# Layer 1 of a four-layer graph network: attention applied ahead of W, logits as row sums on VectorE, all queues in a new order

**Profiler page.** How to read it: one execution, slowest core, us unless ns; L and a number is a source line. 1 busy time by engine, 2 the same in 40 slices (tenths; PEclk the granted TensorE clock), 3 DMA queues, 4 the chain that set the end, 5 groups by cost and what they waited for, 6 DMA issues and landing times.

```text
span 298.1 us, 7304 instructions; the slowest of 8 cores (296.3 to 298.1 us)
## 1 busy us (share of the span) xinstructions
PE 291.0 (98%) x2433; PEld 269.8 (91%) x2433; DVE 244.1 (82%) x905; ACT 193.0 (65%) x630; POOL 72.5 (24%) x98
## 2 busy tenths in 40 slices
PE   8999899999999999999999999999999999999995
PEld 3698799999999999989999999999999999989895
DVE  2699899999989998898998626898997868648994
ACT  1546865789757884794659662955865785428671
POOL 2101112324461043023413041613120334400001
PEclk9999999999999999999999999999999999999999
DMA  5955451200010000020000000100000001100002
GB/s 138 287 160 146 62 166 35 56 18 20 0 40 0 2 18 3 4 70 2 18 3 36 2 0 2 54 2 0 8 31 2 0 2 38 36 2 0 2 3 71
DMA packets 14895, 11.49 MB, mean 39 GB/s; under 512 B 2949, under 2 KB 13962, under 8 KB 14858
## 3 DMA queue, kind: packets, MB, share of 16 engines
q1 hardware_dynamic: 14858, 11.03, 13.2%
HBM read 8.93 MB, written 2.10 MB: 37 GB/s over the span
## 4 chain that ended last, share of the span: by engine, by line
PE 87%; DVE 5%; DMA 3%; ACT 1%; issue 1%; POOL 1%; SPq 1%; DVEq 0%; ACTq 0%
PE ps L1561 77%; PE ps L1864 5%; PE ps L1575 3%; DMA x<-x 3%; POOL rstd L365 1%; DVE stats L943 1%; DVE hn L956 1%; PE ps L1732 1%; PE ps L1693 1%; ACT area_a L664 1%; PE ps L1671 1%; DVE ot_lo L1165 0%; DVE h_lo L967 0%; SPq L266 0%; DVE edge L1015 0%
## 5 line engine op out<-in xcount | busy, mean ns | idle before, releaser
L365 POOL TENSOR_TENSOR rstd<-veps,expo 128x2 f32<-128x2 f32 x32 | 25.3, 791 | 107.7 <-DVE veps L951 107.6
L664 ACT ACTIVATE area_a<-ps,row_max 128x128 f32<-128x128 f32 x128 | 45.5, 404 | 8.4 <-DVE row_max L1143 8.4
L1143 DVE CUSTOM_DVE_ANT_0 ps<-penalty,ps 128x128 f32<-128x128 f32 x128 | 32.4, 325 | 2.0 <-PE ps L1561 2.0
L664 ACT ACTIVATION_READ_ACCUMULATOR area_a<-ps,row_max 128x1 f32 x128 | 31.1, 244 | 0.0
L943 DVE BATCH_NORM_STATS2 stats<-x 128x6 f32<-128x256 f32 x64 | 23.8, 413 | 4.5 <-DMA x<-x 4.3
L1561 PE MATMUL ps<-k_lo,h_hi 128*128 128x256 f32 (+1 forms) x96 | 27.0, 292 | 0.1
L404 POOL TENSOR_TENSOR x_biased<-x,bias_rows 128x512 f32<-128x512 f32 x8 | 10.6, 1323 | 63.7 <-DVE x L1174 48.4
L1561 PE MATMUL ps<-k_hi,h_hi 128*128 128x256 f32 (+1 forms) x96 | 26.1, 282 | 0.0
L1160 DVE TENSOR_TENSOR area_b<-ps,bias_T 128x512 f32<-128x512 f32 x32 | 21.3, 683 | 3.9 <-PE ps L1864 3.7
L1561 PE MATMUL ps<-k_hi,h_lo 128*128 128x256 f32 (+1 forms) x96 | 24.2, 294 | 0.0
L1153 DVE TENSOR_TENSOR area_a<-area_a,inv_exps 128x512 f32<-128x512 f32 x32 | 22.0, 690 | 0.3
(11 more groups left out here) (167 smaller groups left out, 929.5 us busy)
## 6 DMA issues: line engine op xcount, KB each, us to landing
x<-x SPq DMA_DIRECT2D x8, 256.0 KB, 3.6
out_x<-x SPq DMA_DIRECT2D x8, 256.0 KB, 2.2
area_a<-l_wqkv SPq DMA_DIRECT2D x3, 512.0 KB, 7.2
adj_ij<-adj SPq DMA_DIRECT2D x8, 128.0 KB, 5.5
adj_ji<-adj_t SPq DMA_DIRECT2D x8, 128.0 KB, 2.3
area_b<-l_wk SPq DMA_DIRECT2D x3, 256.0 KB, 7.3
area_c<-l_w SPq DMA_DIRECT2D x2, 256.0 KB, 8.5
area_c<-l_wout SPq DMA_DIRECT2D x1, 512.0 KB, 7.4
```

The lines of the kernel that those rows point to most:

```text
L365: gp.tensor_tensor(rstd[k][n % 2][:, :], veps[k][n % 2][:, :], expo[:, :], ALU.pow).then_inc(sem[f"rstd{k}"], 1)
L664: e = act.activation(half(exps, q)[:, i, :], bank(f"dots{q}", n)[:, i * N:(i + 1) * N], ACT.Exp, bias=half(row_max, q)[:, i:i + 1], scale= ...
L1143: last = dve.tensor_tensor_reduce(out=scores, in0=penalty[n % 2][:, q // 2, :], in1=scores, scale=1.0, scalar=CAP, op0=ALU.add, op1=ALU.mi ...
```

**Starting point.**

| | before |
|---|---|
| time, median of 3 runs | 299.8 us (299.55 to 300.05) |
| the profiled execution | 299.88 us, slowest span 298.1 us |
| TensorE (PE) busy | 291.0 us (98%), 2433 matmuls |
| weight loads (PEld) busy | 269.8 us (91%) |
| VectorE (DVE) busy | 244.1 us (82%), 905 instructions |
| ScalarE (ACT) busy | 193.0 us (65%) |
| GpSimd (POOL) busy | 72.5 us (24%) |
| chain that ended last | PE 87%, DVE 5%, DMA 3% |
| granted TensorE clock | 0.999 to 1.000 on all cores |

**Computes.**

```python
h = jnp.maximum(_layernorm(x, axis=-1), 0.0)          # in front of each layer
x = x + layer(h, adj)                                 # residual, four layers

def L1(hidden_state, adj, W, a):                      # the layer that changes
    Wh = jnp.einsum('bsi,io->bso', hidden_state, W)   # [128, 128, 256]
    Wh1 = Wh @ a[:OUT_F, :]
    Wh2 = Wh @ a[OUT_F:, :]
    e = leaky_relu(Wh1 + jnp.swapaxes(Wh2, 1, 2), 0.2)
    attention = softmax(where(adj > 0.5, e, -9e15), axis=1)
    return elu(jnp.einsum('bst,bto->bso', attention, Wh))
```

**Patch.** In layer 1 the attention is multiplied with h1 first and the product (z1) with W afterwards. ScalarE now normalizes x1 and applies the ReLU in one activation with a shift that VectorE computes; there is no transposition of h1 and no split of it, and z1 is split instead. The two logits of a node are row sums of h1 times W.a, four `tensor_tensor_reduce` of 128 x 256 for each pair on VectorE, with W.a held as rows on all partitions (`att1_rows`, made once by eight matmul passes of 256 columns in place of the eight of two columns). W for this layer is 256 columns wide instead of 258. Twelve dummy matmuls run at the start, one after the second transposition step, eight single ones between pairs 1 and 4, one at the very end (22 in all, 23 before). The order of the DMA, GpSimd, ScalarE, VectorE and TensorE queues is new, and so is the table of PSUM banks.

```diff
-    WARM_UP = 13
+    WARM_UP = 12
...
-        h1_hi = sb("h1_hi", [P, C, G, N], f32r)
-        h1_lo = sb("h1_lo", [P, C, G, N], f32r)
+        hn1 = slots("hn1", 2, [P, G, D])
+        product = sb("product", [P, G, 2, D])
+        z1_hi = sb("z1_hi", [P, C, G * N], f32r)
+        z1_lo = sb("z1_lo", [P, C, G * N], f32r)
+        att1_rows = sb("att1_rows", [P, 2, D])
...
-            def attention1_hi():
-                act.wait_ge(sem["att1_cols"], 1)
-                copy(hi["w1"][:, :, D:EXT], bank("att1", 1)[:, 0:2 * C].rearrange("p (c n) -> p c n", c=C)).then_inc(sem["att1_cols"], 1)
+            def attention1_rows():
+                act.wait_ge(*upto("ATT1", 1))
+                copy(att1_rows[:, :, :], bank("att1", 1)).then_inc(sem["att1_rows"], 1)
...
-            def f_h1(n):
-                again(act, "WH", n, 1)
-                act.wait_ge(*upto("T_h1", n))
-                act.activation(h1_hi[:, :, :, :], bank("T_h1", n), ACT.Relu).then_inc(sem["h1_hi"], 1)
-
-            def f_wh(n):
+            def f_apply1(n):
+                again(act, "Z1", n, 2)
+                act.wait_ge(*upto("shift1", n))
+                for g in range(G):
+                    act.activation(hn1[n % 2][:, g, :], x1(n)[:, g, :], ACT.Relu, bias=shift[1][:, n % 2, g:g + 1],
+                                   scale=rstd[1][n % 2][:, g:g + 1]).then_inc(sem["hn1"], 1)
+
+            def f_z1(n):
                 again(act, "H_PRIME", n, 1)
-                act.wait_ge(*upto("wh_logits", n))
-                for g in range(G):
-                    last = copy(wh[:, g, :], bank_of("WH", n, g)[:, 0:D])
-                last.then_inc(sem["wh"], 1)
+                act.wait_ge(*upto("Z1", n))
+                copy(z1_hi[:, :, :], bank("Z1", n)).then_inc(sem["z1_hi"], 1)
...
-            def attention1_lo():
-                dve.wait_ge(sem["att1_cols"], 2)
-                dve.tensor_tensor(lo["w1"][:, :, D:EXT], bank("att1", 1)[:, 0:2 * C].rearrange("p (c n) -> p c n", c=C),
-                                  hi["w1"][:, :, D:EXT].bitcast(fp32), ALU.subtract).then_inc(sem["att1_cols"], 1)
...
-            def f_apply1(n):
-                again(dve, "T_h1", n, 1)
-                norm_apply(1, x1(n), n)
-
-            def f_h1_lo(n):
-                dve.wait_ge(*upto("h1_hi", n))
-                lo_relu(bank("T_h1", n), h1_hi, h1_lo, "h1_lo")
+            def f_z1_lo(n):
+                dve.wait_ge(*upto("z1_hi", n))
+                dve.tensor_tensor(z1_lo[:, :, :].rearrange("p c n -> p (c n)"), bank("Z1", n),
+                                  z1_hi[:, :, :].bitcast(fp32).rearrange("p c n -> p (c n)"), ALU.subtract)\
+                    .then_inc(sem["z1_lo"], 1)
...
             def f_wh_logits(n):
                 again(dve, "COL_LOGITS1", n, 1)
                 again(dve, "logits1", n, 1)
-                dve.wait_ge(*upto("WH", n))
-                for g in range(G):
-                    last = dve.tensor_copy(wh_logits[:, g, :], bank_of("WH", n, g)[:, D:EXT])
+                if n == 1:
+                    dve.wait_ge(*upto("att1_rows", 1))
+                for g in range(G):
+                    dve.wait_ge(sem["hn1"], n * G - (G - 1 - g))
+                    for k in range(2):
+                        last = dve.tensor_tensor_reduce(out=product[:, g, k, :], in0=hn1[n % 2][:, g, :], in1=att1_rows[:, k, :], scale=1.0,
+                                                        scalar=0.0, op0=ALU.mult, op1=ALU.add, accum_out=wh_logits[:, g, k:k + 1])
                 last.then_inc(sem["wh_logits"], 1)
...
-            def keep_clock(count):
+            def keep_clock(i, count, /, **after):
+                free(after)
+                if i == 1:
+                    pe.wait_ge(sem["const_set"], 1)
                 for _ in range(count):
-                    mm(bank("warm", 1), warm[:, 0:P], warm[:, :])
-
-            def attention_columns(o, w_t, first):
+                    mm(bank("warm", i), warm[:, 0:P], warm[:, :])
...
-                attention_columns(bank("att1", 1), w1_t, 2).then_inc(sem["att1_cols"], 1)
+                for k in range(2):
+                    for c in range(C):
+                        last = mm(bank("att1", 1)[:, k * D:(k + 1) * D], vec[:, c, 2 + k:3 + k].broadcast_to([P, P]), w1_t[:, c, :],
+                                  start=(c == 0), stop=(c == C - 1))
+                last.then_inc(sem["ATT1"], 1)
...
-            def f_transpose1(n, /, **after):
-                free(after)
-                transposes(bank("T_h1", n), 1, n).then_inc(sem["T_h1"], 1)
-
-            def products1(n):
-                return [as_stationary(bank_of("WH", n, g)[:, 0:EXT], g, h1_hi, h1_lo, "w1") for g in range(G)]
-
-            def f_wh_hi(n, /, **after):
-                free(after)
-                split(pe, "w1", n)
-                if n == 1:
-                    pe.wait_ge(*upto("att1_cols", 1))
-                pe.wait_ge(*upto("h1_hi", n))
-                for region in products1(n):
-                    hi_first([region])
-
-            def f_wh_lo(n):
-                pe.wait_ge(*upto("h1_lo", n))
-                lo_last(products1(n)).then_inc(sem["WH"], 1)
-
             def f_logits1(n, /, **after):
                 free(after)
                 pe.wait_ge(*upto("wh_logits", n))
...
 
             def f_attend1(n, /, **after):
                 free(after)
-                pe.wait_ge(*upto("wh", n))
                 pe.wait_ge(*upto("att1", n))
                 for g in range(G):
-                    last = mm(bank("H_PRIME", n)[:, g * D:(g + 1) * D], edge1[:, g, :], wh[:, g, :])
-                last.then_inc(sem["H_PRIME"], 1)
+                    for c in range(C):
+                        at = (c * G + g) * N
+                        last = mm(bank("Z1", n)[:, at:at + N], hn1[n % 2][:, g, c * P:(c + 1) * P], edge1[:, g, :])
+                last.then_inc(sem["Z1"], 1)
+
+            def products1(n):
+                return [as_stationary(bank("H_PRIME", n)[:, g * D:(g + 1) * D], g, by_pair(z1_hi), by_pair(z1_lo), "w1") for g in range(G)]
+
+            def f_wh_hi(n, /, **after):
+                free(after)
+                split(pe, "w1", n)
+                pe.wait_ge(*upto("z1_hi", n))
+                hi_first(products1(n))
+
+            def f_wh_lo(n):
+                pe.wait_ge(*upto("z1_lo", n))
+                lo_last(products1(n)).then_inc(sem["H_PRIME"], 1)
...
-            pe.wait_ge(sem["const_set"], 1)
-            keep_clock(WARM_UP)
-            pe.wait_ge(sem["const_set"], 3)
-            keep_clock(3)
             attention_constant()
-            keep_clock(1)
+            keep_clock(1, WARM_UP)
+            f_transpose0(1)
             attention0()
-            keep_clock(1)
-            f_transpose0(1)
-            keep_clock(3)
-            f_hop2_hi(1, att0=1)
+            keep_clock(2, 1)
+            attention1()
+            f_hop2_hi(1)
             f_hop2_lo(1)
-            biases(c0=1)
-            keep_clock(1)
+            biases()
             f_logits0(1)
+            f_hop0(1)
             f_transpose0(2)
-            f_hop1(1, sup2=1)
-            attention1(bias_rows=1)
-            f_trans_T(1, trans=1)
-            f_hop0(1, bias_rows=1)
+            f_hop1(1)
+            f_trans_T(1)
+            f_hop2_hi(2)
             f_agg1(1)
-            f_hop2_hi(2, sup2=1, h0_lo=2)
+            f_transpose0(3, h0_lo=2)
+            f_hop2_lo(2)
             f_agg0(1)
...
+            keep_clock(3, 1)
+            keep_clock(4, 1, sup2=2)
+            f_logits0(2)
+            keep_clock(5, 1)
+            f_hop2_hi(3)
+            f_hop1(2, att1_rows=1)
+            f_hop0(2, h0_lo=3)
+            keep_clock(6, 1)
+            f_trans_T(2)
+            f_hop1(3)
             f_agg1(2)
             f_hop2_lo(3)
-            f_transpose1(1, sup2=2)
+            f_logits1(1)
+            f_transpose0(4)
             f_agg0(2)
-            f_logits0(3, sup2=3)
-            f_wh_hi(1, h0_lo=3, trans_T=2)
-            f_transpose0(4, h1_lo=1)
+            keep_clock(7, 1)
+            keep_clock(8, 1)
+            keep_clock(9, 1, sup2=3)
+            keep_clock(10, 1)
+            f_logits0(3, neg_max1=1)
+            f_hop0(3)
+            f_attend1(1)
+            f_hop2_hi(4, x1=2)
+            f_wh_hi(1)
+            f_trans_T(3, z1_lo=1)
             f_wh_lo(1)
...
             s_project_lo(0, 8)
-            s_project_lo(1, 8)
+            keep_clock(11, 1)
...
```

More of the change, by code:

```diff
@@ L759, in _ @@
+            f_z1(4)
+            relu_hi(2, 2)
+            f_trans_T(6)
+            relu(2, 2)
+            f_apply2(3)
+            s_sup_b(2)
+            f_agg1(6)
+            f_zt(3)
+            s_exps(2, 1)
+            s_exps(3, 1)
+            s_exps(0, 1)
+            relu_hi(1, 3)
+            relu(1, 3)
+            f_h0(7)
+            s_v(1)
+            s_exps(1, 1)
+            s_h3(2)
+            s_sup_a(3)
             f_neg(4)
-            f_exp_adj(2)
```

(308 more changed lines are left out.)

1174 lines of the change are left out of this document (444 added, 730 removed), and 39 rows, old and new, of the table BANK.

**Forecast.** The prediction took TensorE to bound the kernel, busy 291.0 of 298.1 us. From 299.8 us it took 4.2 us of saved TensorE work and added 1.0 us of new waits, giving 296.6 us, range 293.0 to 300.8.

**Effect.** The kernel now needs 3.2% more time.

The kernel became slower: the ratio to the kernel before is 1.0324 (95% interval 1.0301 to 1.0348), 309.1 and 309.7 us in two runs against 299.7 us.

The account below looks back on a forecast made before the run.

Parts of the forecast that it names:

- TensorE's saving: Over the whole kernel, TensorE's own work was forecast to fall by about 4.2 us.
- the transpositions of layer 1: 32 of the 96 transposition passes of normalized rows on TensorE go away, forecast to save 4.9 of 14.6 us.
- the rows of W.a: Eight TensorE passes of 256 columns replace eight narrow ones: at most 2.1 us, about 1.2 us more than before.
- the attention product: On TensorE, the same columns in smaller pieces: 8.3 us before, forecast about the same after.
- I charge 1 us of new waits: Charge of 1.0 us added to the forecast time for new waits, with VectorE already nearly full from 15 to 60 us.
- the forecast of VectorE's work: About 1.2 us more VectorE work per pair, near 10 us in all, so VectorE ends near 254 us.
- The row sums: Four row sums over 256 elements per pair on VectorE, estimated at 0.4 to 0.5 us each.
- The rival that was named: VectorE lacks room up to 60 us, later pairs start 4 to 5 us late: about 301.5 us; chance of slower 0.17.

**Why the prediction was wrong.**

**The outcome and its main cause.** The kernel was forecast to become 3 us faster (296.6 us, range 293.0 to 300.8) and became slower by 3.24% (3.01 to 3.48), about 9.7 us. The main cause is that VectorE ran out of time: its busy time rose by 11.8 us (244.1 to 255.9 us), it was busy 57.4 of 60 us between 60 and 120 us, and TensorE, which before idled 7.1 us in all, idled 15.5 us. Of the 8.4 us of new waiting, 2.4 us came at the start and 5.4 us between 60 and 240 us. Those times are of one core at full clock, whose span grew by 6.1 us; the slowest cores, which set the metric, showed a mean clock of 0.994 and grew by more. What shows the cause is the run with the row sums cut to 32 of 256 features, GpSimd's bias additions cut to 32 of 256 columns and the dummies put first: it took 0.9993 times the kernel before (0.9970 to 1.0016), with VectorE busy 242.9 us. With VectorE's time given back the loss is gone, though the forecast gain of 3 us is not there either.

**TensorE's saving was right as a direction; its size showed only where TensorE hardly waited.** It was put at 4.2 us, 4.9 of it the transpositions of layer 1, less 1.2 us for the rows of W.a. The transpositions went from 14.6 to 10.8 us, the attention product from 8.3 to 8.5 us, the rows of W.a took 1.9 us, and TensorE's busy time fell by 2.3 us in all on the core read here, by about 0.9 us in the median of the cores at full clock. With those two cuts and the dummies first, TensorE was busy 286.6 to 287.6 us on the six cores at full clock, against 289.8 to 291.2 us before, about 3.4 us less, and core 1 spanned 294.9 us where it spanned 297.5 us before. In the changed kernel the new waits were several times the saving.

**The failed step: "I charge 1 us of new waits".** That term stood for about 10 us of added VectorE work. On the core read here the new waits of TensorE were 8.4 us, and the kernel lost 9.7 us. VectorE's growth was compared with the whole span, where it fits, and booked as almost free although VectorE was already busy 28.50 of 30 us between 30 and 60 us. Adding three unused row sums per pair to the kernel before, with nothing else changed, raised VectorE by 8.5 us and cost 1.50% (1.31 to 1.69), 4.5 us. In the changed kernel with the dummies first, cutting the row sums to 32 of 256 features took 7.3 us from VectorE and gave back about 3 us.

**What the forecast of VectorE's work left out: GpSimd in its way.** That VectorE's busy time came out near the forecast (about 10 us more, measured 11.8) was luck. What VectorE's rows took beyond the median of their kind sums to 10.8 us after and 2.7 us before, so about 8 us of the growth are instructions that stood still, a term put at nothing, and only about 4 us are added work, which was put at about 10. The row sums were among what was priced too high: where nothing held them they began 0.35 us apart (28.93, 29.28, 29.63 us), against 0.4 to 0.5 us in the forecast. A pair of normalizations took 2.05 us instead of 0.74 while GpSimd added bias rows for 1.31 us, and one row sum took 1.49 instead of 0.42 us in the same situation. With the dummies first, cutting only GpSimd's additions took 5.5 us from VectorE and brought the ratio from 1.0262 to 1.0097, 4.9 us. This is the most that any single edit gave back. The same cut in the kernel before gave 0.9996 (0.9987 to 1.0006): there the two engines hardly met.

The Trainium skill, page "SBUF — State Buffer", section "Who interferes with whom", says that VectorE and GpSimd share a pair of SBUF ports, that a VectorE instruction with two SBUF inputs contends with a GpSimd instruction that reads SBUF, that one in a two-port mode, which `tensor_scalar` can enter, contends with GpSimd too, and that the one which issues second "fully blocks" until the first is done. The trace agrees in the main: the low part of the weight g3, which reads two SBUF tensors, started at 61.97 us, 0.10 us after an addition of GpSimd that ended at 63.18 us, and ended at 63.72 us, which is 0.54 us behind it; by itself such an instruction takes 0.68 us, so at most 0.14 us of it went by before that. Of the two normalizations that took 2.05 us, the first ended 0.15 us behind the addition and takes about 0.40 us by itself, so some of its work had been done earlier. The same section says that an instruction with at most one SBUF input outside those modes does not contend, and the trace agrees as far as it shows the case: all 64 statistics of 128 x 256 took between 0.396 and 0.430 us, among them the one pair, begun at 67.97 us, beside which an addition of bias rows ran from 68.08 us on.

**The start, not foreseen.** The new TensorE queue begins with a constant that needs a load, so TensorE started at 3.7 us instead of 1.3 us. With the twelve dummy matmuls put ahead of that constant (the dummies first) the ratio was 1.0262 (1.0233 to 1.0290) instead of 1.0324, about 1.9 us.

**The hole at 41 to 45 us and the clock behind it.** The metric is the slowest core. In the profiled execution with the dummies first, four cores had TensorE idle 2.1 to 2.7 us there and then 3.4 us at a granted clock of 0.5 (1.2 GHz); they took 304.4 to 305.2 us where the others took 301.7 to 302.3 us. Two early places in the new queues open this hole: VectorE's statistics of pair 5, behind a load that could only start once a buffer was free, and GpSimd's masks of pair 1, behind a load that landed at 39.6 us and ahead of the reciprocal standard deviation (rstd) that VectorE needs for pair 2. With a fourth input buffer the load no longer held VectorE up and the time was 305.6 and 306.9 us against 306.9 to 308.1 us; in the first of these executions no core had a stretch at 0.5 before the end and TensorE still waited 2.1 us behind the masks, while in the second three cores had a mean clock of 0.989 to 0.994. A kernel with the masks moved was not tried.

**The rival that was named.** The forecast's way to the other side was VectorE running out of room up to 60 us, ending at about 301.5 us, with a chance of 0.17 for slower. The mechanism was right. The place was later: up to 60 us VectorE was busy 47.8 us against 49.0 before, and it ran full from 60 to 120 us. The size was under a fifth of what came (1.7 of 9.7 us), since the stalls behind GpSimd, the start and the clock came on top. How much of the loss is the added work and how much the order cannot be split cleanly, as the row sums in their new place are themselves among what GpSimd holds up (1.6 us of the 10.8).

**What to carry to other kernels.**

When one engine is at 98% and the next at 95% in the stretch where the change acts, do not price the added work of the second at nothing: in the two cases here it cost about half its size (4.5 us for 8.5 us, and 3 us for 7.3 us). Compare it with that stretch and not with the whole span. Before moving work on VectorE to two-operand SBUF instructions or reordering its queue, list what GpSimd reads from SBUF at that time, and in a trace compare the mean of a VectorE group with its shortest instruction: a mean of 567 ns over 401 ns is a collision to look up in the timeline. In hand-ordered queues, an instruction that waits for a load must not stand ahead of one that others need, on any engine.

**What the runs showed of the hardware.**

In the executions compared here the half clock came after a gap in an otherwise nearly full TensorE queue, lasted 3.4 us in the profile's records and struck only some of the eight cores. The length of the gap alone does not say which. With the dummies first, the four struck cores had gaps of 2.1 to 2.7 us and the others at most 1.2 us. But with three row sums added to the kernel before, all eight cores had a gap of 1.9 us between 32 and 35 us, and three were struck; and with both the row sums and GpSimd's additions cut, two cores with a gap of 2.1 us were struck while core 0, with gaps of 2.3 and 1.8 us, kept its full clock. What decides between such cores stays open. Since the slowest core is what counts, a gap of about 2 us can cost its own length and that of the stretch at half clock on some cores: 2 to 3 us at the end in the run with the dummies first.
